# Eight cores: circular convolution of raw image rows that are loaded a second time onto partitions, with images 1 to 3 convolved inside the token loop

### Which function is being tuned?

```python
def _gn(v, G=32, eps=1e-05): ...        # group norm, 3 channels in a group, no affine
x = x + _L0_conv_ref(_gn(x), ...)       # x: 32 x 96 x 56 x 56
x = x + _L1_conv_ref(_gn(x), ...)       # token mixer: LayerNorm, qkv, linear attention, MLP, projection

def _L0_conv_ref(x, weight, bias, meta_pe):          # weight 96 x 1 x 56 x 1, meta_pe 1 x 96 x 56 x 1
    x = x + meta_pe
    x_cat = concatenate([x, x[:, :, :-1, :]], axis=2)
    out = depthwise convolution of x_cat with weight  # circular over the 56 rows, channel by channel
    return out + bias[None, :, None, None]
```

### Which lines change?

The forward transposes and the normalisation ahead of them are gone. The rows of each image are loaded a second time from memory, straight onto partitions (h on partitions; channels 0 to 63 at partitions 0 to 55, channels 64 to 95 at partitions 64 to 119), in runs of 56 floats, and the raw values are convolved. The norm is applied afterwards: its factor in the final addition (`scalar=gn_a`), its offset as a 96 x 56 table `offsets`, made of the convolved position term, the sum of the filter and the group's mean and deviation. For images 1 to 3 the table is copied by DMA into a 57th row of the filter matrices, against a row of ones in xt; for image 0 it enters as a product in `back`. The filter matrices are loaded once, split over the two partition halves, instead of twice. A convolution part still holds 8 channels per half, of one image: 8 parts an image, 4 of them with both halves. `back` has 16 products of 56 columns a quad instead of 4 of 120. Only image 0 is convolved in the opening, in blocks as its filters and rows land; the 24 parts and 21 quads of images 1 to 3, and the first statistics of images 2 and 3, have places in the loop (6 gaps a slot). Each part in the loop is preceded by 2 products on the zero tile, as before. Blank lines and hunk heads are left out of the diff.

```diff
-CONV_GROUPS = [[0, 1], [2, 3]]
+SECOND = 64
+HALVES = ((0, 0, SECOND), (SECOND, SECOND, C))
+CTOK = SECOND + S
 CONV_CH = 8
-CONV_PARTS = C // CONV_CH
-XG_RING, SCALE_AHEAD = 4, 2
-SECOND = 64
-CTOK = SECOND + S
-COLUMNS = (0, SECOND)
+CONV_PARTS = SECOND // CONV_CH
+BOTH_PARTS = (C - SECOND) // CONV_CH
+XT_RING = 3
+XT_COLS = S + 1
+FILTER_ROWS = S + 1
+BLOCKS = [(0, 16), (16, 32), (32, 48), (48, 64)]
 LAG_QKV, LAG_FC2, LAG_KEY, LAG_A, LAG_FOLD, LAG_QA = 1, 2, 2, 2, 3, 9
...
-KEEP = dict(mean=4, var=3, fwd=1, conv=3, back=4)
+KEEP = dict(mean=4, var=4, conv=2, pos=3, back=1)
...
+def opening():
+    aggr, mean, var, offset = gn_steps("in", 0)
+    steps = kept(stats("in", 0) + [aggr, mean, var] + conv_parts(0) + [("pos", 0), offset])
+    setups = {1: 0, 2: 1, 3: 2, 4: 3, 5: 4}
+    for q, back in enumerate(quads("back", 0)):
+        steps += kept([back]) + ([("setup", setups[q])] if q in setups else [])
+        steps += [("stats", "mid", 0, q - 1)] * (q > 0)
+    aggr, mean, var, shift = gn_steps("mid", 0)
+    next_image = stats("in", 1)
+    steps += [("stats", "mid", 0, QUADS - 1), aggr] + next_image[:2] + kept([mean]) + next_image[2:4] + kept([var]) + next_image[4:]
+    aggr_1, mean_1, var_1, offset_1 = gn_steps("in", 1)
+    return steps + [shift, aggr_1] + kept([mean_1, var_1]) + [offset_1, ("keep", KEEP_LAST)]
+FILL_GAPS = (1, 3, 4, 7, 9, 11)
+PARTS = [
+    (conv_parts(1), 3),
+    (stats("in", 2), 6),
+    (quads("back", 1), 11),
+    (stats("mid", 1), 12),
+    (gn_steps("in", 2)[:1], 17),
+    (gn_steps("in", 2)[1:], 18),
+    (gn_steps("mid", 1)[:1], 19),
+    (gn_steps("mid", 1)[1:], 20),
+    (stats("in", 3), 20),
+    (conv_parts(2), 23),
+    (gn_steps("in", 3)[:1], 30),
+    (gn_steps("in", 3)[1:], 31),
+    (quads("back", 2), 33),
+    (stats("mid", 2), 34),
+    (gn_steps("mid", 2), 41),
+    (conv_parts(3), 44),
+    (quads("back", 3), 53),
+    (stats("mid", 3), 54),
+    (gn_steps("mid", 3), 61),
 ]
+PLACED = sorted(((first + i, step) for steps, first in PARTS for i, step in enumerate(steps)), key=lambda x: x[0])
...
+            sp.dma_start(filt[:], filter_d).then_inc(s_vecs, 16)
+            for row, low, high in HALVES:
+                sp.dma_start(pe_t[row:row + S, 0:high - low], pe_d[:, low:high]).then_inc(s_pe, 16)
             for p, (first, end) in enumerate(PIECES):
                 part = slice(TILE * first, TILE * end)
                 sp.dma_start(x1[:, 0, part], x_d[0, :, part]).then_inc(s_load0[p], 16)
                 if p == 1:
                     sp.dma_start(const[:], consts).then_inc(s_ident, 16)
-            for dst, src in [(vecs[:], vecs_d), (pe_c[:], pe_d)]:
-                sp.dma_start(dst, src).then_inc(s_vecs, 16)
+            def rows_of(i, low, high):
+                return x[i, low:high].rearrange("c h w -> h c w")
+            def ones(i):
+                for row, _, _ in HALVES:
+                    sp.dma_start(xt[row + S:row + S + 1, i % XT_RING], ones_d).then_inc(s_ones[i], 16)
+            def image_rows(i):
+                for row, low, high in HALVES:
+                    sp.dma_start(xt[row:row + S, i % XT_RING, 0:high - low, 0:S], rows_of(i, low, high)).then_inc(s_xt[i], 16)
+            def offset_rows(i):
+                sp.wait_ge(s_offset, i + 1)
+                for row, low, high in HALVES:
+                    sp.dma_start(circ[row + S:row + S + 1, 0:high - low], offsets[low:high, i, :]).then_inc(s_rows[i], 16)
+            for b, (start, end) in enumerate(BLOCKS):
+                for row, low, high in HALVES:
+                    if low + start < high:
+                        sp.dma_start(circ[row:row + S, start:end], circ_d[:, low + start:low + end]).then_inc(s_block[b], 16)
+                        sp.dma_start(xt[row:row + S, 0, start:end, 0:S], rows_of(0, low + start, low + end)).then_inc(s_block[b], 16)
             for dst, src in weights:
                 sp.dma_start(dst, src).then_inc(s_const, 16)
             sp.dma_start(x1[:, 1, :], x_d[1]).then_inc(s_load[1], 16)
+            image_rows(1)
+            ones(1)
+            offset_rows(1)
             sp.dma_start(x1[:, 2, :], x_d[2]).then_inc(s_load[2], 16)
-            for r, col in enumerate(COLUMNS):
-                sp.dma_start(circ[col:col + S], circ_d).then_inc(s_circ[r], 16)
-            for i in range(3, B):
-                sp.dma_start(x1[:, i, :], x_d[i]).then_inc(s_load[i], 16)
+            image_rows(2)
+            ones(2)
+            sp.dma_start(x1[:, 3, :], x_d[3]).then_inc(s_load[3], 16)
+            sp.wait_ge(s_back, quad_count(0, QUADS - 1))
+            image_rows(3)
+            ones(3)
+            for i in (2, 3):
+                sp.wait_ge(s_conv, part_count(i - 1, CONV_PARTS - 1))
+                offset_rows(i)
...
-            def conv_fwd(i, q):
-                dst = bank_for(("fwd", i, q))
-                place, count = xg_place(i, q)
-                pe.wait_ge(s_xg[place], count)
-                for k in range(CH):
-                    src = xg[:, place, k].rearrange("p r h -> p (r h)")[:, 0:CTOK]
-                    mm = pe.transpose(dst[0:CTOK, C * k:C * k + C], src, ident[0:C, 0:C])
-                mm.then_inc(s_fwd, 1)
-            def conv(g, p):
-                dst = bank_for(("conv", g, p))
-                if p == 0:
-                    for i in CONV_GROUPS[g]:
-                        pe.wait_ge(s_fwd_out, quad_count(i, QUADS - 1))
-                    if g == 0:
-                        for r in range(len(COLUMNS)):
-                            pe.wait_ge(s_circ[r], 16)
-                w = WP * CONV_GROUPS[g][0]
-                N, n_ch = WP * len(CONV_GROUPS[g]), CONV_CH
-                if not is_early(("conv", g, p)):
+            def conv(i, p):
+                dst = bank_for(("conv", i, p))
+                if i == 0:
+                    b = next(b for b, (_, end) in enumerate(BLOCKS) if CONV_CH * p < end)
+                    pe.wait_ge(s_block[b], 64 if in_both(p) else 32)
+                    pe.wait_ge(s_pe_col, 2)
+                elif p == 0:
+                    for loaded in (s_xt, s_ones, s_rows):
+                        pe.wait_ge(loaded[i], 32)
+                if not is_early(("conv", i, p)):
                     keep_clock(dst, KEEP_LATE)
                 pe.matmul(dst[0:C, 0:1], ident[0:C, 0:C], ident[0:C, 0:1], start=True, stop=True)
-                for k in range(n_ch):
-                    c = n_ch * p + k
-                    for r in COLUMNS:
-                        mm = pe.matmul(dst[r:r + S, N * k:N * k + N], circ[r:r + S, c, :], xt[r:r + S, c, w:w + N],
+                n, k = conv_cols(i), filter_rows(i)
+                for j in range(CONV_CH):
+                    c = CONV_CH * p + j
+                    for row, _, _ in HALVES[:2 if in_both(p) else 1]:
+                        mm = pe.matmul(dst[row:row + S, n * j:n * j + n], circ[row:row + k, c, :], xt[row:row + k, i % XT_RING, c, 0:n],
                                        start=True, stop=True)
                 mm.then_inc(s_conv, 1)
+            def to_channel_rows(dst, i, w, start=True, stop=True):
+                for row, low, high in HALVES:
+                    mm = pe.matmul(dst[low:high], xt[row:row + S, i % XT_RING, 0:high - low, w], ident[row:row + S, row:row + S],
+                                   start=start, stop=stop)
+                return mm
+            def conv_position(i):
+                dst = bank_for(("pos", i))
+                pe.wait_ge(s_conv_out, part_count(i, CONV_PARTS - 1))
+                to_channel_rows(dst[:, 0:S], i, S).then_inc(s_pos, 1)
             def conv_back(i, q):
                 dst = bank_for(("back", i, q))
-                if q == 0:
-                    g = next(g for g, images in enumerate(CONV_GROUPS) if i in images)
-                    pe.wait_ge(s_conv_out, part_count(g, CONV_PARTS - 1))
-                for k in range(CH):
-                    t = PAIR * SECOND * k
-                    mm = pe.transpose(dst[0:C, t:t + CTOK], xt[:, :, WP * i + CH * q + k], ident[0:CTOK, 0:CTOK])
+                n = CH * PAIR
+                if i == 0:
+                    pe.wait_ge(s_offset, 1)
+                    pe.matmul(dst[0:C, 0:n * S], ident[0:C, 0:C], offsets[:, 0, :].unsqueeze(1).broadcast_to([C, n, S]),
+                              start=True, stop=False)
+                elif q == 0:
+                    pe.wait_ge(s_conv_out, part_count(i, CONV_PARTS - 1))
+                for k in range(n):
+                    mm = to_channel_rows(dst[:, S * k:S * k + S], i, n * q + k, start=i > 0, stop=i > 0 or k == n - 1)
                 mm.then_inc(s_back, 1)
             def conv_step(step):
                 if step[0] in PE_STEPS:
                     PE_STEPS[step[0]](*step[1:])
-            PE_STEPS = dict(setup=setup, mean=gn_mean, var=gn_var, fwd=conv_fwd, conv=conv, back=conv_back)
```

(157 more changed lines are left out.)

### Where does the old version spend its time?

One profiled execution on the slowest core, in us unless ns is written; L12 is line 12 of the kernel. 1 busy time (PEld: TensorE's weight loads), 2 busy tenths in 40 slices (PEclk: granted clock), 3 DMA queues, 4 the chain that ended last, 5 costly groups with the idle time before them and its releaser, 6 DMA issues.

```text
span 387.7 us, 8675 instructions; the slowest of 8 cores (375.7 to 387.7 us)
## 1 busy us (share of the span) xinstructions
PE 352.9 (91%) x2881; PEld 289.2 (75%) x2881; DVE 306.8 (79%) x949; ACT 266.7 (69%) x607; POOL 256.8 (66%) x340
## 2 busy tenths in 40 slices
PE   7696798998999989889999998999999999998985
PEld 2464577886887778778878886888788888886852
DVE  6379267653799989986899999899988888888695
ACT  1378248633887878776878886888788888885152
POOL 8145113002478898876979886898899989987141
PEclk9667799999999999996999999999999999999699
DMA  7998200000000000000000000300000030000016
GB/s 194 223 163 188 52 2 3 2 3 2 2 3 1 1 3 0 2 0 3 0 3 0 3 0 2 124 3 3 1 1 2 3 125 2 0 3 1 2 35 214
DMA packets 3335, 13.26 MB, mean 34 GB/s; under 512 B 1228, under 2 KB 2316, under 8 KB 2604
## 3 DMA queue, kind: packets, MB, share of 16 engines
q1 hardware_dynamic: 3292, 12.72, 13.7%
HBM read 7.91 MB, written 4.82 MB: 33 GB/s over the span
## 4 chain that ended last, share of the span: by engine, by line
PE 57%; DVE 11%; issue 9%; DMA 9%; POOL 8%; ACT 3%; SPq 2%; POOLq 0%; DVEq 0%; ACTq 0%
DMA shared<-in_circ 9%; PE p_out L779 4%; PE p_out L733 4%; PE p_tok L706 4%; PE p_hid L686 3%; PE p_out L686 3%; PE p_hid L687 3%; PE p_hid L688 3%; PE p_out L687 3%; PE p_out L688 3%; PE p_qkv L686 3%; PE p_qkv L687 3%; PE p_qkv L688 3%; PE p_ch L567 2%; PE p_root L640 2%
## 5 line engine op out<-in xcount | busy, mean ns | idle before, releaser
L461 POOL TENSOR_TENSOR hid_lo<-hid,hid_hi 128x448 fp32r<-128x448 f32 x55 | 62.4, 1154 | 0.7 <-ACT hid_hi L1282 0.7
L1275 ACT ACTIVATE hid<-p_hid,b 128x448 f32<-128x448 f32 x84 | 53.6, 638 | 7.4 <-PE p_hid L688 4.7
L1268 ACT ACTIVATE first<-p_qkv 112x192 f32<-112x192 f32 x112 | 36.7, 328 | 31.6 <-PE p_qkv L688 30.1
L1282 ACT CAST hid_hi<-hid 128x448 fp32r<-128x448 f32 x84 | 48.2, 574 | 7.1 <-PE p_out L688 6.2
L1411 POOL TENSOR_TENSOR ln_r<-ln_ve,pool_k 112x4 f32<-112x4 f32 x28 | 28.2, 1008 | 26.6 <-DVE ln_ve L997 26.0
L1420 POOL TENSOR_TENSOR xn_lo<-xn,xn_hi 96x448 fp32r<-96x448 f32 x28 | 31.9, 1139 | 10.6 <-ACT xn_hi L1252 10.5
L1013 DVE TENSOR_REDUCE ss<-first 112x32 f32<-112x384 f32 x56 | 30.6, 547 | 9.8 <-ACT first L1269 9.8
L686 PE MATMUL p_qkv<-w_qkv_lo,xn_hi 128*112 128x288 f32 x112 | 35.7, 319 | 0.0
L1269 ACT COPY first<-p_qkv 112x192 f32<-112x192 f32 x112 | 35.6, 318 | 0.0
L686 PE MATMUL p_out<-hid_lo,w_2p_hi 128*96 128x448 f32 x84 | 31.6, 377 | 3.3 <-issue 3.3
L467 POOL TENSOR_TENSOR shared<-shared,y 112x384 f32<-112x384 f32 x27 | 23.5, 876 | 16.5 <-DVE y L1054 16.5
(11 more groups left out here) (214 smaller groups left out, 1022.7 us busy)
## 6 DMA issues: line engine op xcount, KB each, us to landing
x<-in_x SPq DMA_DIRECT2D x3, 1176.0 KB, 22.7
out<-x SPq DMA_DIRECT2D x3, 1176.0 KB, 5.6
shared<-in_circ SPq DMA_DIRECT2D x2, 1176.0 KB
out<-x SPq DMA_DIRECT2D x7, 168.0 KB, 2.9
x<-in_x SPq DMA_DIRECT2D x3, 336.0 KB, 4.8
hid<-in_fc_w SPq DMA_DIRECT2D x2, 144.0 KB, 5.4
const<-in_consts SPq DMA_DIRECT2D x1, 208.0 KB, 5.5
x<-in_x SPq DMA_DIRECT2D x1, 168.0 KB, 6.5
```

What stands on the lines that cost most here:

```text
L461: ops.tensor_tensor(hid_lo[:, m], hid[:, m], hid_hi[:, m].bitcast(F32), ALU.subtract).then_inc(s_hid_lo[m], 1)
L1268: nc.scalar.activation(sqr[:, k, :], src[0:TOK, 0:2 * C], ACT.Square, scale=ROOT_SCALE)
L1275: nc.scalar.activation(hid[:, m], p_hid[:, 0:TILE], ACT.Silu, bias=b_1[:, m:m + 1]).then_inc(s_silu, 1)
L1282: nc.scalar.copy(hid_hi[:, m], hid[:, m]).then_inc(s_hid_hi, 1)
```

### How fast was the old version?

| | |
|---|---|
| median of 3 runs (lowest to highest) | 383.21 us (382.84 to 384.81) |
| span of the profiled execution, slowest core (2) | 387.7 us; its own time is not recorded beside it |
| spans of the 8 cores | 375.7 to 387.7 us |
| mean granted TensorE clock, core 0 / core 2 | 0.982 / 0.952 |
| busy on core 2: PE, DVE, ACT, POOL | 91%, 79%, 69%, 66% |
| DMA | 13.26 MB, of it 7.91 MB read from memory |

### Did it help?

New time over old: 1.512, so slower.

The changed kernel took 581.04 us (median of five, 576.88 to 600.02) against 383.21 us: ratio 1.512, 95% interval 1.505 to 1.519. In the profiled execution all eight cores are alike, with spans of 571.3 to 579.2 us and mean granted clocks of 0.776 to 0.788.

What follows compares the result with a forecast made beforehand. TensorE and VectorE were each taken as about 85% busy in the loop, with the opening waiting on loads. The opening gives 33 us off, the loop 28 us on: 5 us faster, 378 us, range 363 to 392.

Steps and rivals of the forecast that it cites:

- a quad should cost as much as a part, 0.97 us: Way back to channel rows: with eight pairs of products a quad costs 0.97 us, against 0.65 us before.
- The opening: Before the loop: loads of image 0 land near 32 us and the loop starts near 56 us, 33 us earlier.
- the 165 GB/s that the prediction went by: Row load of image 0: rate of the busiest load stretch, giving 7 us for 1.2 MB; 15 us was taken.
- the 56 us forecast: End of the opening: the loop starts near 56 us, in place of 89.3 us.
- the 33 us forecast: Opening: the loop starts 33 us earlier than before.
- The four terms of the forecast, 32, 2, 12 and 8 us: Opening: loads land near 32 us, then 2 us last parts, some 12 us quads with additions and statistics, 8 us norms.
- The reading that TensorE stood until the filters landed at 42.2 us: Opening of the kernel before: TensorE stands until 42.2 us, then 47 us of work until the loop starts at 89.3 us.
- The parts in the loop: Loop: 24 convolution parts with their zero products cost 33 us on TensorE, where 4 parts cost 6 us.
- Some 8 us: First nine slots, 84 us with TensorE idle about 10%: some 8 us of added work go into that idle time.
- its terms, 33 less 8: Loop: parts and quads add 33 us on TensorE, some 8 us go into idle time; growth given as 28 us.
- the 9 us of VectorE: Loop: moved statistics take 9 us of VectorE in the first nine slots.
- The rival named: Opening: 224-byte runs load at a third of the rate, loop starts 12 us later, 392 us; slower by over 0.5% given 0.28.

### Why was the prediction wrong?

**Main cause of the outcome.** The prediction said 378 us, 5 us faster, and the kernel took 581 us, 198 us slower. The cause is the pair of products in the way back from h on partitions to channels on partitions: its two halves have stationary operands of 64 and of 32 columns, and at each change of width the overlap of the two halves is lost. A quad (eight such pairs) took 5.0 to 5.9 us. With zeros filling the upper half to 64 columns it took 2.02 us and the kernel 457.5 us, 124 us less. In the kernel before, whose pairs are equally wide, narrowing the upper half from 56 to 32 columns lifted a convolution part (eight pairs too) from 0.97 us to 3.70 us at the higher clock and 5.44 us at the lower one, and the kernel from 384.9 to 506.9 us. The Trainium skill, TensorEngine Tiling (Array Packing), section Key Properties, says: "Changing tiling mode (not just tile) drains the TensorE". If the mode goes by the width of the stationary operand, a pair of 64 and 32 columns changes it twice; the traces agree, with 0.6 to 0.7 us a pair (5.03 to 5.94 us over eight) against 0.25 us for 64 and 64.

**The step that failed: "a quad should cost as much as a part, 0.97 us".** It took the price of the part (eight pairs, 56 columns moved) for products that differ in the width and in the stride of the stationary operand. The part's row before, on core 3, has one width for both halves:

```profile
L640 PE MATMUL p_conv<-xt,shared 56*56 56x56 f32 x96 | 3.1, 215 | 0.0
```

The diff has `dst[low:high]` with 64 and 32 channels. Both differences cost. The second is the stride: the operand gathers 64 values 57 elements apart. Its load took 210 ns; with equal widths and one row of 56 neighbouring values in its place the load took 128 ns, the quad 0.96 us and the kernel 416.3 us (it leaves the transposition out, and not the products). So of 5.0 to 5.9 us, 0.96 us is what the prediction had, 1.06 us goes with the strided loads, and the rest, 3.0 to 3.9 us, with the alternation of widths and the lower clock that came with it. On one core all products of the way back kept TensorE busy 162.9 us, 59.1 us with equal widths, 29.3 us with neighbouring values, against 16.9 us of transposes before.

**The clock was not in the sum.** The mean granted clock fell from 0.97 to 0.79 on one and the same core. In the stretch from the loop's start to the first query product (slots 0 to 9), the loop's own work, without convolution parts, quads and what belongs to them, kept TensorE busy 81 us after, 61 us with equal widths and 60 us before: 20 us in this stretch come with the lower level. The equal widths gave back 104 us of the products of the way back but 135 us of that core's span.

**The opening: too hopeful by 8 us even with cheap quads.** The prediction had the filters and rows of image 0 on chip near 32 us, with the 224-byte runs of the row loads at half the rate of long ones. The last packets of these rows went at 25 us, and with equal widths the last part of image 0 ended at 30.5 us: the loads came earlier than forecast and were not what slowed the kernel. The runs are slower than long ones, though: between 34 and 40 us, when only rows were loaded, the DMA engines moved 128 GB/s, where long loads before had reached 220 (the 165 GB/s that the prediction went by were not the busiest stretch). Seven quads at up to 5.9 us, each with a product for the offset that the sum did not have (1.5 us at the lower clock), moved the loop's start to 105.1 us, against the 56 us forecast and 84.8 us before on the same core. With the cheap quads it was 59.7 us: of the 33 us forecast 25 are there. (The four terms of the forecast, 32, 2, 12 and 8 us, make 54, not 56.) The reading that TensorE stood until the filters landed at 42.2 us was wrong too: between 20 and 30 us it was busy 8.75 of 10 us.

**The parts in the loop were sized too low.** The 24 convolution parts of images 1 to 3 were to cost 33 us, with the products on zeros ahead of them. In slots 0 to 9 of the kernel with equal widths they cost 48.9 us (convolution 26.9, products on zeros 15.6, the small product ahead 6.4), against 7.5 us in slots 0 to 9 before. A part that uses one half of the array takes 0.96 us too, no less than one with both; the first three ran at the lower clock, 1.7 us each.

**Little went into idle time.** Some 8 us were to be hidden in the tenth of the slots in which TensorE stood idle. With both flaws of the quads taken out, slots 0 to 9 took 141.5 us against 84.5 before, 57 us more: 42 us for the parts and the products that go with them, 11 us for quads, 1 us for the loop's own work, and 3 us more idle time (12.4 us against 9.0). Parts and quads use one bank in turn, and 6 of the 12.4 us are TensorE's waits for ScalarE's or VectorE's reading of it. (The forecast let the loop grow by 28 us; its terms, 33 less 8, give 25, and the 9 us of VectorE are in no sum.)

So the price of the quad is not the only step that failed: even at the 0.96 us that the prediction gave it, the kernel stays 31.6 us slower than before (416.3 against 384.7) and outside the range. The saved opening, 25 us, is less than the 57 us by which these slots grow.

**The rival named** (slow 224-byte loads, 392 us) was not what happened. The range, 363 to 392, covered errors in loads and places, none in the price of a product.

### What carries over to other kernels?

Before products for two halves of the array are paired, look at the width of both stationary operands: pairs of 56 and 56 columns took 0.12 us, pairs of 64 and 32 took 0.6 to 0.7 us, and a fill of zeros was worth 124 us. A price is taken over from another line only if operand widths and strides are the same; where they differ, the price is the least certain term, and the range has to hold it. Here, work moved from the opening into a loop that TensorE held came back almost in full: 53 of the 57 us by which ten slots grew were TensorE's added products, those on zeros and the small ones included.

### What did the runs show of the hardware?

- Alternating stationary widths (56 rows, fp32): 5.03 to 5.94 us for eight pairs of 64 and 32 columns, against 2.02 us for 64 and 64. Eight pairs of 56 and 32 columns took 3.70 us at the higher clock and 5.44 us at the lower; 56 and 56 with neighbouring values 0.97 and 1.70 us. With all products of one width ahead of those of the other a quad took 3.1 to 3.7 us.
- The load of a stationary operand depends on its stride: 210 ns for 64 fp32 columns 57 elements apart, 161 ns for 96 columns 112 apart, against 128 ns for 56 neighbouring columns and 133 ns for 112. With the load the pace of the pairs fell, from 2.02 to 0.96 us for eight.
- A TensorE busy 98% by its records was granted 0.52 of the full clock while pairs of unequal width ran.
- Products of the two halves into one bank at the same columns, on different partitions, did overlap: 16 of them in 0.96 us, the time of 8 products of one half.
- Loads of images in 224-byte runs moved 128 GB/s where they ran alone; long loads had reached 220 GB/s in the kernel before.
